# First x tile finished ahead of the second, and a new order of the work on all five engines, in a two-layer graph attention kernel

## The chip, the cores and the metric

The kernel runs on the 8 NeuronCores of one Trainium2 chip. The batch of 16 graphs is cut into 8 pairs, and every core does the same program on its own two graphs; nothing passes between cores. A core has TensorE (PE; PEld is its weight load), VectorE (DVE), ScalarE (ACT), GpSimd (POOL) and SyncE (SP); SP and ACT also issue DMAs here (SPq and ACTq in the rows). The metric is the device time of the slowest core in microseconds (us).

## The reference

Each graph has 1024 nodes with 512 features, x of shape (16, 1024, 512), and an adjacency matrix of 0 and 1. Two graph attention layers of 8 heads with 64 features each run one after the other, each followed by a residual and a layer norm:

```python
def _L0_gnn_ref(h, adj, W_l, W_r, a):
    Wh_l = jax.nn.leaky_relu((h @ W_l).reshape(B, H, N, d), SLOPE)
    Wh_r = jax.nn.leaky_relu((h @ W_r).reshape(B, H, N, d), SLOPE)
    e = Wh_l @ a + jnp.swapaxes(Wh_r @ a, 2, 3)
    att = jax.nn.softmax(jnp.where(adj[:, None, :, :] > 0, e, NEG), axis=-1)
    return jax.nn.elu((att @ Wh_r).reshape(B, N, H * d))

def _L1_gnn_ref(x, adj, W, a1, a2):
    h = jnp.einsum('bnf,hfo->bhno', x, W)
    s1 = jnp.einsum('bhno,ho->bhn', h, a1)
    s2 = jnp.einsum('bhno,ho->bhn', h, a2)
    e = jax.nn.leaky_relu(s1[..., :, None] + s2[..., None, :], negative_slope=ALPHA)
    attn = jax.nn.softmax(jnp.where((adj > 0)[:, None, :, :], e, NEG_INF), axis=-1)
    return concat_heads(jnp.einsum('bhnm,bhmo->bhno', attn, h))

x = _layernorm(x + _L0_gnn_ref(x, adj, L0_gnn_W_l, L0_gnn_W_r, L0_gnn_a))
x = _layernorm(x + _L1_gnn_ref(x, adj, L1_gnn_W, L1_gnn_a1, L1_gnn_a2))
```

(The helper `concat_heads` stands for the transpose and reshape of the reference.) In layer 0 the row term of e is the same for a whole row and falls out of the softmax, so W_l isn't needed.

## The kernel before, in words

**Tiles.** A graph is 8 tiles of 128 nodes. A tile is named (graph, tile): (0,0) to (0,7) and (1,0) to (1,7). Every product that must be exact to fp32 is made of a high and a low part: ScalarE copies the fp32 value to the rounded type (`hi`), VectorE takes the difference (`lo`), and TensorE adds hi x hi, hi x lo and lo x hi in PSUM. This splitting is the stage `split_x` (x tiles, L675 on ScalarE and L874 on VectorE), `load_w0` (L668, L869), `split_w1`, `weigh0` and so on.

**Layer 0.** `first0` projects tiles (0,0) and (0,1) as the weights W_r arrive in four pieces; `project0` does each further tile with twelve matmuls of 512 columns (L1151 to L1153). Tile n's split waits for the projection of tile n-2, because two buffers `xT_hi`, `xT_lo` are used in turn. ScalarE applies the leaky ReLU (`leaky`, L684), GpSimd multiplies with a (`leaky`, L558), VectorE sums (`score`, L887). The maximum over all nodes (`top0`, `turn_top0`, `spread_top0`) goes over TensorE (L1185, L1189) and back, then come the exponentials and the weighted features `xs_sum` (`weigh0`). Meanwhile the adjacency tiles come in through two buffers (`load_adj`, issued by ScalarE, L664), VectorE turns them into 0 and 1 (`mask`, L880, into `at32` for the first graph and `at32b` for the second), and the weights W of layer 1 are loaded by SP (L471), split, turned on TensorE (`turn_w1`, L1167) and multiplied with a1 and a2 (`weigh_w1`, L1175). `sum0` (L1203) multiplies the masks with the weighted features, sixteen sums per graph with three PSUM buffers, each divided on VectorE (`divide0`, L935 and L937). `elu`, `stats0`, `scale0`, `shift0` and `norm0` make the rows of x1, which SP stores to a scratch tensor in HBM (L489) through a ring of four row buffers and loads back in another layout (`load_x1`, L497).

**Layer 1.** `split_x1` turns an x1 tile on TensorE (L1213), alternating between two PSUM buffers, and splits it; `project1` projects it. Then, per unit of one head and half a graph: `spread` broadcasts scores on TensorE (L1259), `gates` (L1034 on VectorE) compares them and masks the result, `sums1` (L1300) and `all1` (L1276) multiply, ScalarE evicts, GpSimd combines and adds to the residual, and the layer norm and the store of the result end the kernel.

**What sets the order.** Nothing is scheduled at run time. `streams` gives for every stage the list of its keys, and the table `ORDER` gives for every engine the order of the stages; `run` walks one engine's list and emits the stage's instructions with its next key. Waits are semaphores inside the stages, so an engine that stands at a wait holds up everything behind it on its own list, DMAs it issues included. The end of `first0` reads:

```python
for k in range(1, KC):
    pe.wait_ge(w0_hi_ready, k + 1)
    for n in range(2):
        pe.matmul(ps_four[:, n, :], xT_hi[n][:, k, :], w0_hi[:, k, :], start=False, stop=False)
        pe.matmul(ps_four[:, n, :], xT_lo[n][:, k, :], w0_hi[:, k, :], start=False, stop=False)
    pe.wait_ge(w0_ready, k + 1)
    for n in range(2):
        mm = pe.matmul(ps_four[:, n, :], xT_hi[n][:, k, :], w0_lo[:, k, :], start=False, stop=(k == KC - 1))
        if k == KC - 1:
            mm.then_inc(projected, 1)
```

## Time and profile before

| | |
|---|---|
| median of 3 runs | 391.53 us (391.39 to 392.83) |
| profiled execution | 390.11 us |
| its span, slowest core (core 6) | 388.4 us |
| spans of the 8 cores | 386.4 to 388.4 us |
| TensorE busy | 370.5 us (95%), 2827 matmuls |
| VectorE busy | 304.7 us (78%) |
| GpSimd busy | 264.8 us (68%) |
| ScalarE busy | 261.1 us (67%) |
| HBM read, written | 25.20 MB, 8.39 MB |
| mean granted TensorE clock, core 6 | 0.988 |

The span is the time from the first to the last instruction of one core; the time of the execution is a little longer. All rows are of core 6, the slowest. A busy share counts the time in which an engine has an instruction in work; matmuls are pipelined, so that one can begin while the one before it ends, and a busy TensorE is not one at its peak. `[1.27 <-DVE xT_lo L874]` at the end of a row means that the engine stood idle for 1.27 us before this instruction and that VectorE's instruction of line 874 ended the wait. Landing times of DMAs are counted from the issue.

### The profile page before, as it was taken

Reading aid. Unit: us, or ns where it says so; the run is one execution under the profiler, and the core shown is the slowest. Engines: PE = TensorE matmul, PEld = TensorE weight load, DVE = VectorE, ACT = ScalarE, POOL = GpSimd, SP = SyncE. Lnnn points to the kernel's source line nnn. Section 1 sums busy time; section 2 is a strip of 40 time slices with the busy share of each in tenths; the row PEclk is TensorE's granted clock in tenths of the full one; section 3 lists DMA queues with packets and bytes.
Section 4 is the critical chain, followed back from the end, with each engine's and each line's share of the span. In section 5 each row is a group of like instructions: output and inputs, shape, how many; then the busy total and the mean of one; then the engine's idle time right before and its main releaser. Section 6 shows DMA issues by size and latency. Waiting matters only on the chain.

```text
span 388.4 us, 7925 instructions; the slowest of 8 cores (386.4 to 388.4 us)
## 1 busy us (share of the span) xinstructions
PE 370.5 (95%) x2827; PEld 356.7 (92%) x2827; DVE 304.7 (78%) x586; ACT 261.1 (67%) x737; POOL 264.8 (68%) x270
## 2 busy tenths in 40 slices
PE   7899999999999999999999999999999999999960
PEld 6688889999999998999999999999999999999960
DVE  2366688998868643248798898999999999898993
ACT  4365254076464664656577788789998988977983
POOL 2425378496835365446549889989999999979662
PEclk9999999999999999999999999999999999999995
DMA  8868957504287626060000000000000600100115
GB/s 210 202 197 225 249 124 233 191 2 149 68 243 246 164 99 166 10 148 16 2 2 2 3 0 3 0 2 3 1 2 29 189 3 2 56 2 1 56 56 162
DMA packets 19899, 34.11 MB, mean 88 GB/s; under 512 B 6034, under 2 KB 6034, under 8 KB 19860
## 3 DMA queue, kind: packets, MB, share of 16 engines
q1 hardware_dynamic: 17556, 25.21, 22.7%
q10 hardware_dynamic: 2304, 8.39, 7.9%
q8 instruction: 23, 0.38, 0.4%
q14 instruction: 16, 0.13, 0.1%
HBM read 25.20 MB, written 8.39 MB: 86 GB/s over the span
## 4 chain that ended last, share of the span: by engine, by line
PE 88%; DMA 3%; ACT 2%; DVE 2%; POOL 2%; issue 1%; SPq 0%; POOLq 0%; ACTq 0%
PE ps_ax L1276 15%; PE ps_four L1300 14%; PE ps_y L1300 14%; PE ps_y L1203 11%; PE ps_ax L1203 5%; PE ps_four L1151 3%; PE ps_four L1152 3%; PE ps_four L1153 3%; PE ps_y L1235 2%; PE ps_y L1234 2%; PE ps_y L1227 2%; PE ps_y L1233 2%; PE ps_y L1229 2%; PE ps_y L1228 2%; PE ps_four L1259 2%; DMA hh<-adjT 1%
## 5 line engine op out<-in xcount | busy, mean ns | idle before, releaser
L1034 DVE SCALAR_TENSOR_TENSOR gate<-ps_four,fac,at 128x512 fp32r<-128x512 f32 x256 | 171.6, 740 | 10.1 <-PE ps_y L1300 8.2
L1276 PE MATMUL ps_ax<-xs,at 128*128 128x260 f32 x512 | 73.5, 286 | 0.0
L1300 PE MATMUL ps_four<-xs,gate 128*128 128x260 f32 x512 | 69.1, 283 | 0.0
L1276 PEld LDWEIGHTS ps_ax<-xs,at 128*128 128x128 f32 x512 | 66.9, 188 | 1.5 <-issue 0.4
L1300 PE MATMUL ps_y<-xs,gate 128*128 128x260 f32 x496 | 66.4, 282 | 0.0
L1300 PEld LDWEIGHTS ps_four<-xs,gate 128*128 128x128 f32 x512 | 65.1, 188 | 0.6 <-DVE gate L1034 0.2
L1300 PEld LDWEIGHTS ps_y<-xs,gate 128*128 128x128 f32 x496 | 62.7, 188 | 0.2
L819 ACT ACTIVATE ax<-ps_ax,fac 128x130 f32<-128x130 f32 x128 | 40.4, 373 | 20.8 <-PE ps_ax L1276 20.6
L620 POOL TENSOR_TENSOR xs<-xw,xs 128x1040 fp32r<-128x1040 f32 x16 | 35.9, 2242 | 16.2 <-ACT xs L804 16.2
L634 POOL TENSOR_TENSOR ev<-ev 128x520 f32<-128x520 f32 (+1 forms) x32 | 34.8, 1088 | 10.5 <-ACT ev L840 10.4
L637 POOL TENSOR_TENSOR ev<-ev,ax 128x520 f32<-128x520 f32 (+1 forms) x32 | 37.9, 1186 | 5.4 <-ACT ax L819 1.3
L856 ACT ACTIVATE ev<-ev,rden 128x64 f32<-128x64 f32 x124 | 32.7, 346 | 3.0 <-DVE rden L1069 2.9
L579 POOL TENSOR_TENSOR x_res<-x_res,rows_in 128x512 f32<-128x512 f32 x16 | 21.5, 1352 | 17.5 <-DMA x_res<-x 16.2
L566 POOL TENSOR_TENSOR xw<-wh,frp 128x520 f32<-128x520 f32 x16 | 19.8, 1249 | 18.7 <-ACT frp L707 11.7
L558 POOL TENSOR_TENSOR rows_in<-wh,a_bc 128x512 f32<-128x512 f32 x16 | 21.4, 1356 | 16.1 <-ACT wh L684 8.8
L732 ACT ACTIVATE x_res<-x_res,nbias,rstd 128x512 f32<-128x512 f32 x31 | 23.6, 811 | 12.8 <-DVE nbias L971 12.8
L651 POOL TENSOR_TENSOR x_res<-x_res,ev 128x256 f32<-128x256 f32 (+1 forms) x32 | 23.0, 726 | 8.6 <-ACT ev L856 8.6
L614 POOL TENSOR_TENSOR xw<-hh,p 128x780 f32<-128x780 f32 x16 | 24.4, 1522 | 5.6 <-ACT p L770 4.6
L675 ACT ACTIVATE xT_hi<-hh 128x512 fp32r<-128x512 f32 x16 | 10.1, 630 | 24.9 <-PE ps_four L1153 13.1
L874 DVE TENSOR_TENSOR xT_lo<-hh,xT_hi 128x512 fp32r<-128x512 f32 x16 | 13.0, 812 | 15.2 <-ACT xT_hi L675 15.1
L837 ACT ACTIVATE ev<-ps_four,fac 128x130 f32<-128x130 f32 x64 | 21.6, 373 | 3.6 <-PE ps_four L1300 3.0
L1151 PE MATMUL ps_four<-w,xT_hi 128*128 128x512 f32 x56 | 22.7, 406 | 1.3 <-DVE xT_lo L874 1.3
(181 smaller groups left out, 826.6 us busy)
## 6 DMA issues: line engine op xcount, KB each, us to landing
hh<-adjT ACTq DMA_DIRECT2D x16, 512.0 KB, 5.2
x_res<-x_scratch SPq DMA_DIRECT2D x24, 256.0 KB, 5.5
hh<-xT SPq DMA_DIRECT2D x16, 256.0 KB, 5.2
x_res<-x SPq DMA_DIRECT2D x16, 256.0 KB, 5.1
x_scratch<-x_res SPq DMA_DIRECT2D x16, 256.0 KB, 2.2
out<-x_res SPq DMA_DIRECT2D x16, 256.0 KB, 2.2
x_res<-W_r SPq DMA_DIRECT2D x4, 256.0 KB, 6.0
x_res<-W SPq DMA_DIRECT2D x4, 256.0 KB, 6.7
```

Source lines behind the costliest of these rows:

```text
L614: pool.tensor_tensor(xw[:, 0:S, :, :], hh[b][:, 0:S, h, :].unsqueeze(2).broadcast_to([P, S, 2, C]), p12[b][:, 0:S, :, h].unsqueeze(3).broa ...
L620: pool.tensor_tensor(xs[:, n % Q, :, 1:4:2, :], xw[:, :, :, :], xs[:, n % Q, :, 0:4:2, :].bitcast(F32), ALU.subtract).then_inc(xs_ready, 1)
L634: pool.tensor_tensor(e[:, :, 0:2, :], e[:, :, 0:2, :], e[:, :, 2:4, :], ALU.add).then_inc(ev2_ready, 1)
L637: pool.tensor_tensor(e[:, :, 0:2, :], e[:, :, 0:2, :], ax[n // 2 % 2][:, 0:tiles(m), head, :, :], ALU.add).then_inc(ax_added, 1)
L732: act.activation(r, r, ACT.Identity, scale=rstd[i][:, c:c + 1], bias=nbias[i][:, c:c + 1]).then_inc(normed, 1)
L819: ins = act.activation(ax[j % 2][:, i, e, :, :], ps_ax[:, e * 2 * C:(e + 1) * 2 * C].rearrange("p (a c) -> p a c", a=2), ACT.Copy, scale=f ...
L856: ins = act.activation(e[:, i, 3, 0:d], e[:, i, 2, 0:d], ACT.Copy, scale=rden[m % EV][:, i:i + 1])
L1034: ins = dve.scalar_tensor_tensor(out=gate[m % 2][:, u, :], in0=ps_b[m % 2], scalar=fac[b][:, 0, u, h:h + 1], in1=at32[:, u, half * NH:(hal ...
L1151: pe.matmul(y, hi[:, k, :], w0_hi[:, k, :], start=(k == 0), stop=False)
L1203: mm = pe.matmul(ps_sum[s % 3][:, 0:Q * C], at0[b][:, j, c * P:(c + 1) * P], xs0[:, j, part, g * Q:(g + 1) * Q, :], start=(j == 0 and part ...
L1276: mm = pe.matmul(ps_ax[:, 0:4 * C], at32[:, u, c * P:(c + 1) * P], xs[:, s:s + 2, u, 2:4, :].rearrange("p s a c -> p s (a c)"), start=(u = ...
L1300: mm = pe.matmul(gated_sum(M)[:, 0:4 * C], gate[m % 2][:, u, i * P:(i + 1) * P], xs[:, (b * H + h) % Q, u, :, :].rearrange("p a c -> p (a ...
```

## The change

The change has two parts. In `first0`, the three remaining pieces of the first x tile and of the second are done in another sequence: (tile, piece) (0,1), (1,1), (0,2), (0,3), (1,2), (1,3), each with its three matmuls, where before each piece was done for both tiles. And the table `ORDER` has new lists for all five engines. The stages, their keys, their instructions and their waits are the same; each stage still meets its keys in the same sequence. Of the table the first line of TensorE's list stands here:

```diff
     "tensor": (
-        "first0 project0*3 turn_w1*2 project0 turn_w1*2 turn_a project0*4 weigh_w1 project0 turn_top0 weigh_w1 "
...
+        "first0 project0*2 turn_w1*2 project0*2 turn_a turn_w1 project0 turn_w1 project0*3 weigh_w1*2 turn_top0 project0 "
...
-                for k in range(1, KC):
+                for n, k in ((0, 1), (1, 1), (0, 2), (0, 3), (1, 2), (1, 3)):
+                    hi, lo, y = xT_hi[n], xT_lo[n], ps_four[:, n, :]
                     pe.wait_ge(w0_hi_ready, k + 1)
-                    for n in range(2):
-                        pe.matmul(ps_four[:, n, :], xT_hi[n][:, k, :], w0_hi[:, k, :], start=False, stop=False)
-                        pe.matmul(ps_four[:, n, :], xT_lo[n][:, k, :], w0_hi[:, k, :], start=False, stop=False)
+                    pe.matmul(y, hi[:, k, :], w0_hi[:, k, :], start=False, stop=False)
+                    pe.matmul(y, lo[:, k, :], w0_hi[:, k, :], start=False, stop=False)
                     pe.wait_ge(w0_ready, k + 1)
-                    for n in range(2):
-                        mm = pe.matmul(ps_four[:, n, :], xT_hi[n][:, k, :], w0_lo[:, k, :], start=False, stop=(k == KC - 1))
-                        if k == KC - 1:
-                            mm.then_inc(projected, 1)
+                    mm = pe.matmul(y, hi[:, k, :], w0_lo[:, k, :], start=False, stop=(k == KC - 1))
+                    if k == KC - 1:
+                        mm.then_inc(projected, 1)
```

The other lists move whole stages past each other. On SP, W is loaded after five x tiles instead of six, and the stores of x1 rows and the loads of x rows go in pairs instead of fours. On ScalarE, the first adjacency tile is loaded after the fifth x tile's split instead of the third's, and the head selector (`pick`), for which SP's first loads of x rows wait, goes from behind the fourth split to behind the load of the second graph's fifth adjacency tile. In the new file the lines after the table have other numbers, three or four higher.

TensorE, in `first0`, after the second tile's first piece; hi0 and lo0 are the parts of the first x tile, hi1 and lo1 of the second. Before:

```order
L1117 MATMUL ps_xt<-ident 128x128 x8
L1136 MATMUL ps_four<-w0,xT_hi0 128x512
L1137 MATMUL ps_four<-w0,xT_lo0 128x512
L1136 MATMUL ps_four<-w0,xT_hi1 128x512
L1137 MATMUL ps_four<-w0,xT_lo1 128x512
L1140 MATMUL ps_four<-w0,xT_hi0 128x512
L1140 MATMUL ps_four<-w0,xT_hi1 128x512
```

Now:

```order
L1121 MATMUL ps_xt<-ident 128x128 x8
L1140 MATMUL ps_four<-w0,xT_hi0 128x512
L1141 MATMUL ps_four<-w0,xT_lo0 128x512
L1143 MATMUL ps_four<-w0,xT_hi0 128x512
L1140 MATMUL ps_four<-w0,xT_hi1 128x512
L1141 MATMUL ps_four<-w0,xT_lo1 128x512
L1143 MATMUL ps_four<-w0,xT_hi1 128x512
L1140 MATMUL ps_four<-w0,xT_hi0 128x512
```

Before, these six come three times over, and the first tile's last matmul is the seventeenth; now its last is the twelfth, and six of the second tile follow it.

VectorE, while the last tiles of the second graph are projected; at32 is a mask of the first graph (raw tile in hh0), xT_lo0 and xT_lo1 the low parts of x tiles, xs_sum the low part of weighted features, top_one and top_diag the maximum, frp the scores. Before, from the mask (0,5) on:

```order
L880 TENSOR_SCALAR at32<-hh0 128x1024
L874 TENSOR_TENSOR xT_lo1<-hh0,xT_hi1 128x512
L907 TENSOR_REDUCE top_one<-ps_xt 8x1
L909 TENSOR_SCALAR top_diag<-ident,top_one 8x8
L874 TENSOR_TENSOR xT_lo0<-hh0,xT_hi0 128x512
L919 TENSOR_TENSOR frp<-frp,ps_xt 128x64
L880 TENSOR_SCALAR at32<-hh0 128x1024
L925 TENSOR_TENSOR xs_sum<-xw,xs_sum 128x8x65
```

Now, from the mask (0,3) on:

```order
L884 TENSOR_SCALAR at32<-hh0 128x1024
L911 TENSOR_REDUCE top_one<-ps_xt 8x1
L913 TENSOR_SCALAR top_diag<-ident,top_one 8x8
L878 TENSOR_TENSOR xT_lo1<-hh0,xT_hi1 128x512
L923 TENSOR_TENSOR frp<-frp,ps_xt 128x64
L884 TENSOR_SCALAR at32<-hh0 128x1024 x2
L878 TENSOR_TENSOR xT_lo0<-hh0,xT_hi0 128x512
L878 TENSOR_TENSOR xT_lo1<-hh0,xT_hi1 128x512
L929 TENSOR_TENSOR xs_sum<-xw,xs_sum 128x8x65
```

The maximum now comes two masks earlier, and masks (0,4) and (0,5) stand directly ahead of the low parts of tiles (1,4) and (1,5).

TensorE, at the end of layer 0 and the start of layer 1; L1203 and L1206 are the adjacency sums of the second graph, L1213 and L1216 turned x1 tiles of the first graph, L1227 and L1230 the first matmul of layer 1's projection. Before:

```order
L1203 MATMUL ps_ax<-xs_sum,at32b 128x260 x16
L1213 MATMUL ps_xt<-ident,x_res 128x128 x4
L1203 MATMUL ps_y<-xs_sum,at32b 128x260 x32
L1213 MATMUL ps_four<-ident,x_res 128x128 x4
L1213 MATMUL ps_xt<-ident,x_res 128x128 x4
L1227 MATMUL ps_y<-w1,xT_hi0 128x256
```

Now:

```order
L1206 MATMUL ps_ax<-xs_sum,at32b 128x260 x16
L1216 MATMUL ps_xt<-ident,x_res 128x128 x4
L1216 MATMUL ps_four<-ident,x_res 128x128 x4
L1206 MATMUL ps_y<-xs_sum,at32b 128x260 x32
L1216 MATMUL ps_xt<-ident,x_res 128x128 x4
L1216 MATMUL ps_four<-ident,x_res 128x128 x4
L1230 MATMUL ps_y<-w1,xT_hi0 128x256
```

Two turned tiles instead of one stand ahead of the last two adjacency sums, and four instead of three ahead of the first projection.

## Rows read from the trace of the kernel before

**Rows 1.** Stages: us, busy us (instructions) of PE, PEld, DVE, ACT, POOL; clock; DMA share; GB/s

```profile
0.00:14.30 14.30, 11.95 (x51) 9.37 (x51) 3.89 (x6) 4.98 (x8) 5.23 (x18) 1.00 0.85 221
14.30:58.80 44.50, 42.91 (x213) 35.50 (x213) 29.78 (x43) 21.38 (x37) 20.48 (x17) 1.00 0.76 197
58.80:119.70 60.90, 60.90 (x498) 60.38 (x497) 49.99 (x124) 29.10 (x50) 41.28 (x39) 1.00 0.51 150
119.70:180.50 60.80, 59.95 (x494) 59.08 (x493) 32.14 (x70) 36.89 (x98) 29.19 (x29) 1.00 0.43 124
180.50:375.40 194.90, 194.81 (x1578) 192.33 (x1576) 182.29 (x319) 163.45 (x535) 164.15 (x162) 1.00 0.06 20
375.40:388.40 13.00, 0.00 (x0) 0.00 (x0) 6.61 (x28) 5.34 (x11) 4.46 (x10) 0.64 0.42 121
```

**Rows 2.** Timeline of the start: start us, duration us, engine, line, tiles, releaser

```profile
9.85 0.48 PE L1136 MATMUL ps_four<-w,xT_hi 128*128 128x512 f32 x1
...
13.65 0.63 PE L1140 MATMUL ps_four<-w,xT_hi 128*128 128x512 f32 x2
14.14 0.63 ACT L675 ACTIVATE xT_hi<-hh 128x512 fp32r<-128x512 f32 x1 [4.19 <-PE ps_four L1140]
...
14.80 0.69 DVE L874 TENSOR_TENSOR xT_lo<-hh,xT_hi 128x512 fp32r<-128x512 f32 x1 [3.97 <-ACT xT_hi L675]
...
15.55 0.50 PE L1151 MATMUL ps_four<-w,xT_hi 128*128 128x512 f32 x1 [1.27 <-DVE xT_lo L874]
```

**Rows 3.** The third x tile's transfer (L467), issued at 3.6 us: landing

```profile
DMA to landing us min/median/max: 8.5/8.5/8.5
```

**Rows 4.** Chain that ended last: two turns of W, a weighing, two sums

```profile
24.21 0.87 PE ps_y L1167 x8
...
48.70 0.80 PE ps_ax L1175 x8
...
67.40 3.81 PE ps_y L1203 x32
```

**Rows 5.** Landing of the last W transfer (issued 14.29) and seventh x tile (15.91)

```profile
DMA to landing us min/median/max: 7.8/7.8/7.8
...
DMA to landing us min/median/max: 6.8/6.8/6.8
```

**Rows 6.** Timeline of SP: the issue of W

```profile
9.05 6.01 SPq L471 DMA_DIRECT2D x_res<-W  x4
```

**Rows 7.** Timeline at 43 to 46 us: a mask, and TensorE's wait

```profile
43.62 0.69 DVE L880 TENSOR_SCALAR at<-hh 128x1024 fp32r<-128x1024 int32 x1 [0.86 <-DMA hh<-adjT]
...
45.41 0.39 PE L1189 MATMUL ps_xt<-top_diag,ones_sq 128*128 128x8 f32 x2 [0.34 <-DVE top_diag L909]
```

**Rows 8.** Groups from 14.3 to 58.8 us: busy us, mean ns, idle before

```profile
L558 POOL TENSOR_TENSOR rows_in<-wh,a_bc 128x512 f32<-128x512 f32 x10 | 13.2, 1331 | 15.8 <-ACT wh L684 8.8 <-DVE frp L887 6.8
...
L887 DVE TENSOR_REDUCE frp<-rows_in 128x8 f32<-128x512 f32 x9 | 5.9, 678 | 0.5 <-POOL rows_in L558 0.5
```

**Rows 9.** Adjacency transfers (L664): landing, all sixteen, then those of 58.5 and 60.0

```profile
DMA to landing us min/median/max: 3.7/5.2/6.8
...
DMA to landing us min/median/max: 6.1/6.1/6.1
```

**Rows 10.** The second x1 tile's transfer with its landing, and TensorE's first turned tiles

```profile
L497 SPq DMA_DIRECT2D x_res<-x_scratch x1: 432/432/432, 112.6 to 112.6; - x1
...
DMA to landing us min/median/max: 8.1/8.1/8.1
...
119.49 0.60 PE L1213 MATMUL ps_xt<-ident,x_res 128*128 128x128 f32 x4
...
123.74 0.60 PE L1213 MATMUL ps_four<-ident,x_res 128*128 128x128 f32 x4
```

**Rows 11.** Timeline at 152 us: a low part, and TensorE's wait for the maximum

```profile
152.23 0.67 DVE L982 TENSOR_TENSOR xT_lo<-ps_xt,xT_hi 128x512 fp32r<-128x512 f32 x1
...
152.36 0.39 PE L1189 MATMUL ps_ax<-top_diag,ones_sq 128*128 128x8 f32 x2 [0.63 <-DVE top_diag L909]
```

More of the change, by code:

```diff
@@ L21 @@
     "tensor": (
[14 rows of a table removed]
-    "scalar": (
-        "load_w0 split_x*2 load_w0*3 split_x leaky load_adj split_x pick split_x load_adj leaky split_x leaky split_w1 "
-        "turn_w1*2 split_x*2 load_adj leaky*2 load_adj leaky*2 split_x*2 load_adj turn_w1*2 split_x leaky load_adj*2 "
-        "split_x load_adj split_x spread_top0 load_adj weigh0 leaky split_x leaky weigh0*2 split_x low_w1 weigh0 leaky*2 "
[18 rows of a table removed]
-    "vector": (
-        "load_w0 split_x*2 load_w0*3 split_x*4 score*2 split_w1 split_x mask split_x mask score*2 split_x mask split_x "
-        "mask score turn_a score split_x mask score*2 top0 mask split_x turn_top0 split_x spread_top0 mask weigh0 mask "
[13 rows of a table removed]
-    "gpsimd": (
[8 rows of a table removed]
[15 rows of a table added]
+    "scalar": (
+        "load_w0 split_x*2 load_w0*3 split_x*3 load_adj leaky*2 split_w1 split_x leaky*3 turn_w1*2 split_x load_adj*2 "
+        "split_x leaky turn_w1*2 split_x*2 load_adj leaky load_adj split_x leaky split_x load_adj spread_top0 split_x "
+        "load_adj*2 leaky split_x weigh0 low_w1 weigh0 leaky load_adj split_x weigh0 leaky load_adj weigh0 load_adj "
[19 rows of a table added]
+    "vector": (
+        "load_w0 split_x*2 load_w0*3 split_x*4 score split_w1 mask split_x score split_x turn_a score*3 split_x score "
+        "mask*2 split_x*2 score*2 top0 mask turn_top0 split_x spread_top0 mask*2 split_x*2 weigh0 mask low_w1 weigh0 "
+        "split_x mask score weigh0*2 mask*2 score split_x weigh0 mask weigh0 mask divide0 score divide0 score mask weigh0 "
[12 rows of a table added]
+    "gpsimd": (
[9 rows of a table added]
     "sync": (
-        "load_w0 load_xt*2 load_w0*3 load_xt*4 load_w1 load_xt*10 load_rows*4 store_x1*4 load_rows*4 store_x1*4 "
-        "load_rows*4 load_x1*8 store_x1*4 load_rows*4 store_x1*4 load_x1*6 load_residual*2 load_x1*2 load_residual*2 "
-        "store1*4 load_residual*4 store1*12 "),
[4 rows of a table added]
 }
```

110 rows, old and new, of the table ORDER are left out of this document.

## The prediction

> **What bounds the kernel now.** The table by stage comes first [rows 1]: TensorE is idle for 2.35 us before 14.3, for 1.59 between 14.3 and 58.8, not at all in the first adjacency sums, for 0.85 between 119.7 and 180.5, for 0.09 in the whole of layer 1's attention, and then the kernel runs 13.0 us without a matmul. So the time is TensorE's start, a fixed amount of matmul work, a few short waits, and the tail. A new order can win only in those waits or in the tail, and lose wherever it makes a new wait; the other engines count only where TensorE stands behind them. The timeline then shows the longest wait that is not the very beginning [rows 2]: the eighteen matmuls that finish the first two x tiles end at 13.65 + 0.63 = 14.28, ScalarE starts to split the third tile only then (14.14, released by TensorE), VectorE takes the low part from 14.80, and TensorE starts again at 15.55 after 1.27 us idle.
>
> **The change, part by part.** Durations are of the profiled execution: 388.4 us of span, 390.11 us in all, 1.42 below the median of the runs shown (391.53). The sum is made in microseconds against 390.11 and then put on the median.
>
> *First tile ahead.* The eighteen matmuls stay; the first of them ends at 9.85 + 0.48 = 10.33, the last at 14.28, so one follows another after 3.95 / 17 = 0.232 [rows 2], and a projection of twelve takes 2.79. Before, the first tile's last one is the seventeenth (14.05); now it is the twelfth: 10.33 + 11 x 0.232 = 12.88. ScalarE starts 0.09 after it as before (12.97), the split takes 0.63, VectorE's part 0.69, with 0.1 of hand-over in all: 14.39 instead of 15.55, a gain of 1.16. The third x tile must have landed by 12.97. Its transfer took 8.5 us from its issue at 3.6 [rows 3]: 12.1, so 0.9 is spare. Bounds: 0 if it lands over 2 us later, 1.27 if the wait goes whole.
>
> *The W transfers ahead of the sixth x tile.* They are issued on SP after five x tiles now, not six. TensorE turns W after two projections instead of three: 14.39 + 2 x 2.79 = 19.97, where before it was 24.21 [rows 4]. The last W transfer was issued at 14.29 and took 7.8 us [rows 5]: 22.1, too late by 2.1. Two things bring it forward: 256 KB of x no longer ahead of it, 1.2 us at the start's 221 GB/s [rows 1]; and the first adjacency tile (512 KB), which went out at 14.25 beside it and now goes behind the split of the fifth tile, and so behind the third tile's projection (14.39 + 2.79): up to 2.4 us. That gives 18.5 to 20.9, a wait between 0 and 0.9; I take 0.2, near the early end, since both things help. The sixth x tile now stands behind W, where the seventh stood: that one, issued at 15.91, landed 6.8 later at 22.7 [rows 5], less 1.2 at least is 21.5, and it is wanted at 19.97 + 0.87 + 2.79 - 1.45 = 22.2. Hidden.
>
> Against this part speaks a rule of the Trainium skill (DMA: Bandwidth & Descriptors, Specifications, with Queues, rings and completion order): pieces under 512 B don't move at line rate, and each DMA engine takes one issuer's descriptors in ring order. W comes in pieces of 256 B, so by the rule the slow transfer now holds up an x tile. The rows show SP busy for 6.0 us with the issue of this 1 MB [rows 6], which is slow. By the rule W would take the late end, 20.9, and the sum would be 0.7 worse.
>
> *The wait at 45 us.* TensorE stood 0.34 there for the maximum of the scores, which stood on VectorE behind a mask that itself waited for an adjacency transfer [rows 7]. In the new order the mask between is an earlier one, (0,3), and only that. The way of the maximum: the projection of tile (0,7) ends at 33.2, of (1,0) at 36.0; ScalarE splits (1,2) (0.63) and then releases the leaky tile (about as long), GpSimd takes 1.33, the score 0.68 [rows 8], the maximum some 0.2: 39.6. The transfer of (0,3) goes out after 33.2 too and is there by then, so its mask ends at 40.3, just before TensorE turns the maximum at 40.4, and the next step on TensorE comes only one projection later. Gain 0.3 (0 to 0.34). Late next is what follows.
>
> *Masks ahead of other VectorE work.* Mask (0,5) now stands ahead of the low parts of (1,4) and (1,5), and masks (1,2), (1,3) ahead of the first two divisions. Two buffers hold the raw tiles, so tile k+2 goes out when mask k is done. From mask (0,3) at 40.3: tile (0,5) takes 5.2, the median [rows 9], and its mask 0.69 [rows 7], so 46.3 and the low part 47.1. TensorE wants it after ten projections (27.9), four turns (1.74) and four weighings (3.2) [rows 4], and some 0.9 of short steps: 14.39 + 33.7 = 48.1. Covered by 1.0. Further on, mask (0,7) ends at 52.3, (1,1) at 58.3, (1,3) at 64.7, the first division at 65.3; TensorE starts the adjacency sums at 48.1 + 3 x 2.79 = 56.5 and wants that division for its fourth sum, three sums of 1.92 [rows 4] and a projection later: 65.1. So the wait is 0.2 + 4 x (d - 5.2) for transfers of d us: nothing at 3.7, the shortest, 3.8 at 6.1 as two of them took beside the rows of x [rows 9]. Those rows now leave only after ScalarE has made the head selector, which is moved far back, behind the fifth adjacency tile of the second graph, so I take d a little under the median: 0.1.
>
> *The reload between the layers.* Two x1 tiles are turned on TensorE before the last two sums, where one was (119.49 and 123.74 [rows 10]). The second took 8.1 us from its issue at 112.6 to landing [rows 10]. Now it is wanted at about 119.0. If it goes out as before and takes as long, it lands at 120.7: 1.8 of wait. But two rows of x are ahead of it now instead of four, 512 KB or 2.4 us at the rate above: 118.3. I take 0.2 (0 to 1.8).
>
> *The maximum at 151 us.* TensorE stood 0.63 there [rows 11]. The new order puts another turned tile into the gap, but that tile's PSUM buffer is free only when VectorE has done the low part that starts at 152.23 [rows 11]; VectorE now does it first, at about 151.95, and then the maximum. TensorE comes to the projection 0.45 later with 0.44 more work done. 0 (-0.6 to +0.6).
>
> *Attention and tail.* In attention TensorE is never idle [rows 1], and what the others wait for there is TensorE, so a start 1 us earlier moves everything. In the tail VectorE is the busiest, 6.61 us in 28 instructions [rows 1], the same 28 now; one reciprocal moves behind the last gates, and a scale moves ahead of two additions. 0 (-0.4 to +0.4). Where else instructions pass each other, TensorE's queue is full before and I cost it at nothing.
>
> Sum: -1.16 + 0.2 - 0.3 + 0.1 + 0.2 = -0.96, so 389.1 for that execution and 391.5 - 1.0 = 390.5 for the median.
>
> **The rivals.**
> 1. *The gain is lost again.* The front comes early, but the reload between the layers ends when it did, since its stores and loads are a chain of their own. For it: the second x1 tile's 8.1 us. Against it: stores and loads now go in pairs, so that fewer rows stand ahead. At 1.8 instead of 0.2 the sum is +0.64: 392.2 at worst, 391.5 when it just eats the gain; I write 391.8.
> 2. *Slower: masks hold up the divisions.* Place: VectorE's queue, masks (0,5) to (1,3). Price 0.2 + 4 x (d - 5.2); it takes the whole gain from d = 5.45. At 6.1 it costs 3.8, which is 3.7 over the term taken: 394.3. For it: 5.2 is the median of all sixteen, so half of them took longer. Against it: with the rows of x gone from 55 us, little else moves there.
> 3. *More goes.* All bounds on the good side: -1.27 - 0.34 - 0.63 - 0.4 = -2.64: 388.9. For it: each of these waits is on an engine with idle time. Against it: every buffer that comes free sooner asks for a transfer while the DMA engines are 76 to 85% busy [rows 1].
> 4. *The change doesn't do what it says:* the third tile lands after 15 us and its split waits for x instead of TensorE; then the first term is 0 and the time 391.7. Against it: 12.1 [rows 3].
>
> **How the numbers follow.** Forecast 390.5 with 0.53 (its own range 389.6 to 391.3); rivals 1 and 4 together 0.22, rival 2 0.11, rival 3 0.14. A measurement of this kernel can tell about 0.5%, 1.96 us, from no change: faster is below 389.57, slower above 393.49. Faster: rival 3 and an edge of the forecast, 0.14 + 0.06 = 0.20. Slower: most of rival 2 and a little of rival 1, 0.09. Within: 0.71. The range goes from rival 3 to halfway into rival 2, 388.8 to 393.0.
>
> **What would show it.** In the new profile TensorE starts the third tile's projection near 14.4 with an idle of about 0.1, not 1.3. It begins the first adjacency sums (58.8 before) by 57.6, turns the first tile of layer 1 (119.49 before) near 118.5, begins layer 1's sums (180.5 before) near 179.5, and the tail stays 13 us. Wrong would be: idle time of TensorE released by the W tiles near 20 us, by a low part behind a mask near 47, by a division near 65, or by x1 near 119.

## The result and the profile after

The changed kernel took 400.22 us (median of six, 399.29 to 402.43), the one before in the same runs 391.68 us: a ratio of 1.0219 (95% interval 1.0195 to 1.0243), 8.5 us slower. The forecast was 390.5 us with a range of 388.8 to 393.0, and slower had a chance of 0.09: the prediction was wrong. (In some executions here the cores of one die run at a lower granted clock and take some per cent longer; the ratios leave these out.) In the profiled execution the cores came out far apart, where those of before lay within 2 us of each other:

```profile
core 0: 391.6 us, clock 0.989
...
core 3: 394.8 us, clock 0.983
...
core 7: 398.1 us, clock 0.974
```

Core 0 had the full clock in every stage up to the tail, as core 6 had before [rows 1], so it shows what the order alone does. Its stages, in the columns of [rows 1]:

```profile
0.00:14.20 14.20, 12.22 (x51) 9.37 (x51) 4.76 (x7) 5.70 (x8) 4.94 (x18) 1.00 0.88 217
14.20:57.60 43.40, 42.51 (x213) 35.18 (x212) 29.95 (x42) 19.23 (x34) 20.24 (x15) 1.00 0.67 193
57.60:124.30 66.70, 62.13 (x496) 60.73 (x495) 57.11 (x126) 30.62 (x52) 47.99 (x46) 1.00 0.46 146
124.30:185.10 60.80, 59.82 (x495) 59.20 (x494) 31.87 (x66) 35.12 (x93) 25.77 (x24) 1.00 0.37 117
185.10:379.60 194.50, 194.37 (x1578) 192.23 (x1577) 181.85 (x321) 163.44 (x539) 163.84 (x161) 1.00 0.06 20
379.60:391.60 12.00, 0.03 (x1) 0.00 (x0) 6.49 (x28) 6.04 (x12) 4.39 (x10) 0.65 0.41 153
```

On this core the first sum comes 1.1 us early (57.60 against 58.68 on core 6 of before); over the eight cores it comes at 56.5 to 59.4 us, before at 57.3 to 58.7, which in the mean is no gain (58.0 against 58.1). Attention and tail are a little shorter, and one stage carries the whole loss: layer 0's adjacency sums take 66.7 us instead of 60.9 [rows 1], with TensorE idle for 4.6 where it was idle for nothing, and 1.2 us longer busy (62.13 against 60.90). All of it lies between the first graph's first sum (57.60) and the second graph's (97.23): 39.63 us, on core 6 of before 33.77 (58.68 to 92.45). I call this **the stretch** from here on. TensorE's waits behind 14 us on core 0 (engine, line, what it waited for: us in all, times, longest):

```profile
PE ps_four L1154 <- DVE xT_lo L878: 1.9, 2, 1.0
PE ps_ax L1206 <- DVE x_res L941: 1.8, 1, 1.8
PE ps_y L1206 <- DVE x_res L941: 1.7, 1, 1.7
PE ps_xt L1216 <- DVE xT_lo L986: 1.0, 1, 1.0
```

Of the first row 0.9 is at 15 us. Three waits stand in the stretch: 1.0 for the low part of tile (1,7) near 62 us, 1.8 for the third division near 72, 1.7 for the first graph's fourteenth division near 96. All three end with VectorE; ahead of the first, VectorE itself stood idle for 1.09 us for a score that GpSimd delivered late. The timeline of core 0, first VectorE, then GpSimd (start us, duration us, engine, line, tiles, idle before and releaser):

```profile
60.95 0.69 DVE L891 TENSOR_REDUCE frp<-rows_in 128x8 f32<-128x512 f32 x1 [1.09 <-POOL rows_in L562]
61.55 1.03 DVE L878 TENSOR_TENSOR xT_lo<-hh,xT_hi 128x512 fp32r<-128x512 f32 x1
62.51 0.69 DVE L929 TENSOR_TENSOR xs_sum<-xw,xs_sum 128x520 fp32r<-128x520 f32 x1
63.12 0.68 DVE L884 TENSOR_SCALAR at32b<-hh 128x1024 fp32r<-128x1024 int32 x1
63.72 1.55 DVE L929 TENSOR_TENSOR xs_sum<-xw,xs_sum 128x520 fp32r<-128x520 f32 x1
65.19 1.69 DVE L884 TENSOR_SCALAR at32b<-hh 128x1024 fp32r<-128x1024 int32 x1
66.80 0.17 DVE L939 RECIPROCAL rden<-ps_y 128x4 f32<-128x4 f32 x1
...
69.08 1.57 DVE L884 TENSOR_SCALAR at32b<-hh 128x1024 fp32r<-128x1024 int32 x1
70.58 1.68 DVE L929 TENSOR_TENSOR xs_sum<-xw,xs_sum 128x520 fp32r<-128x520 f32 x1
...
72.97 0.42 DVE L941 TENSOR_TENSOR x_res<-ps_ax,rden 128x256 f32<-128x256 f32 x1
...
93.88 1.24 DVE L975 SCALAR_TENSOR_TENSOR nbias<-mv,rstd 128x2 f32<-128x2 f32 x1
```

```profile
61.00 1.04 POOL L575 TENSOR_SCALAR at<-at32b 128x1024 uint8<-128x1024 f32 x1
63.35 1.37 POOL L570 TENSOR_TENSOR xw<-wh,frp 128x520 f32<-128x520 f32 x1 [1.30 <-DVE xs_sum L929]
64.68 3.26 POOL L562 TENSOR_TENSOR rows_in<-wh,a_bc 128x512 f32<-128x512 f32 x2
...
68.91 2.79 POOL L562 TENSOR_TENSOR rows_in<-wh,a_bc 128x512 f32<-128x512 f32 x2
...
93.82 1.29 POOL L583 TENSOR_TENSOR x_res<-x_res,rows_in 128x512 f32<-128x512 f32 x1
```

A mask or a weighing takes 0.68 or 0.69 us when GpSimd stands still, and up to 1.69 when it begins while GpSimd is in work: the weighing at 63.72 begins beside GpSimd's instruction of 63.35 and ends at 65.27, 0.55 after that one (64.72), nearly the 0.69 of a run by itself; the low part at 61.55 ends 0.54 after GpSimd's instruction of 61.00, the weighing at 70.58 ends 0.56 after the pair of 68.91. The mask at 63.12 began ahead of GpSimd's next instruction and took 0.68. No releaser stands at these rows, since the time is lost inside the instruction. It is enough for the waits: between 61.5 us and the third division (72.97) five such instructions took 4.1 us more than by themselves, and TensorE waited 1.8; between 88 and 95 us two weighings and a shift took 2.1 more, and TensorE waited 1.7 for the fourteenth division behind them. The Trainium skill (SBUF — State Buffer, Who interferes with whom) says that VectorE shares a pair of ports with GpSimd, that whoever comes first has it for the whole instruction, and that what contends is a VectorE instruction in a two-port mode, or one with two SBUF inputs against a GpSimd instruction that reads SBUF. By that rule low parts and weighings (two SBUF inputs) suffer, and masks if they run in a two-port mode, and scores (one input) and divisions (from PSUM) don't; the trace agrees, with 0.67 to 0.69 for the seven scores of this stretch and 0.42 to 0.43 for the divisions' products, beside GpSimd or not.

What it costs in the stretch, by VectorE's groups in it (instruction count, busy us, mean ns). Before, core 6:

```profile
L880 DVE TENSOR_SCALAR at32b<-hh 128x1024 fp32r<-128x1024 int32 x7 | 6.2, 880 | 0.9 <-DMA hh<-adjT 0.7
L925 DVE TENSOR_TENSOR xs_sum<-xw,xs_sum 128x520 fp32r<-128x520 f32 x8 | 5.3, 691 | 0.0
...
L971 DVE SCALAR_TENSOR_TENSOR nbias<-mv,rstd 128x2 f32<-128x2 f32 x2 | 0.3, 156 | 0.2 <-POOL rstd L592 0.2
```

After, core 0:

```profile
L884 DVE TENSOR_SCALAR at32b<-hh 128x1024 fp32r<-128x1024 int32 x8 | 8.7, 1091 | 0.3 <-DMA hh<-adjT 0.3
L929 DVE TENSOR_TENSOR xs_sum<-xw,xs_sum 128x520 fp32r<-128x520 f32 x8 | 8.6, 1072 | 0.0
L975 DVE SCALAR_TENSOR_TENSOR nbias<-mv,rstd 128x2 f32<-128x2 f32 x1 | 1.2, 1240 | 0.0
```

Eight weighings at 1.07 us instead of 0.69 are 3.0 more, one shift of 2 columns 1.1, and the masks up to 1.9 (8 x 0.40 over 0.69 now, 7 x 0.19 before): 4 to 6 us of VectorE's time. Core 6 has the shortest masks of before; on its other cores their mean is 928 to 1112 ns, with the same stretch. So the masks had long lost time beside GpSimd, and what is new on every core is the weighings: 691 to 693 ns on all eight cores before, 1063 to 1074 now. VectorE is busy in the stretch for 34.8 to 35.6 us now, before for 29.9 to 31.3: that is more than the whole stretch of before, 33.8.

The slower cores add two things. On cores 1, 2, 3 and 5 the granted clock fell behind the 1.8 us wait, on core 2 to the 1.2 GHz level from 73 to 76 us (0.50), on the others to means between that and the 2.4 GHz level (columns of [rows 1]; core 3, then core 0, which waited as long):

```profile
73.00:76.00 3.00, 2.20 (x12) 2.20 (x13) 2.90 (x9) 0.00 (x0) 2.33 (x2) 0.75 0.82 300
76.00:84.00 8.00, 8.00 (x61) 8.00 (x61) 4.83 (x16) 1.81 (x4) 1.06 (x1) 0.88 0.13 28
```

```profile
76.00:84.00 8.00, 8.00 (x69) 8.00 (x68) 6.20 (x18) 3.57 (x7) 1.85 (x2) 1.00 0.22 66
```

That is 0.25 x 2.2 + 0.12 x 8 = 1.5 us of the time in which TensorE was busy, and the stretch is 41.1 us on core 3; on the four cores it is 41.1 to 41.7, on the other four 39.6 to 40.2. And cores 3, 5 and 7 wait 1.2 to 1.7 us for x1 near 127 us. Core 7 has a clock of 0.94 after that, but cores 4 to 7, one die, all show 0.81 to 0.83 from 20 to 28 us and 0.92 to 0.95 from 135 to 160, cores 4 and 6 without any wait for x1: a lower clock of the whole die, whose cause no run here shows. For core 7 the difference to core 6 of before is +0.2 up to the sums, +8.1 in them (69.0 against 60.9: the stretch 6.4, x1 1.6), +2.8 in the projections (63.6 against 60.8; cores 4 and 6 have 1.0 to 1.2 of that too), -0.3 in attention and -1.1 in the tail: 9.7, as its span has it (398.1 - 388.4).

### The profile page after: what moved, and what is told of

It reads as the page before. It is cut to its first block and busy times, and to the rows that moved or that the text cites. A ratio compares the mean times of both kernels' runs of the same rounds, so it can differ in the third digit from the quotient of the medians.

```text
span 398.1 us, 7925 instructions; the slowest of 8 cores (391.6 to 398.1 us)
## 1 busy us (share of the span) xinstructions
PE 374.7 (94%) x2827; PEld 360.4 (91%) x2827; DVE 313.8 (79%) x586; ACT 260.2 (65%) x737; POOL 266.4 (67%) x270
## 5 line engine op out<-in xcount | busy, mean ns | idle before, releaser
L638 POOL TENSOR_TENSOR ev<-ev 128x520 f32<-128x520 f32 (+1 forms) x32 | 34.8, 1089 | 6.0 <-ACT ev L844 6.0
L562 POOL TENSOR_TENSOR rows_in<-wh,a_bc 128x512 f32<-128x512 f32 x16 | 23.1, 1454 | 16.3 <-ACT wh L688 9.8
L736 ACT ACTIVATE x_res<-x_res,nbias,rstd 128x512 f32<-128x512 f32 x31 | 24.4, 818 | 10.4 <-DVE nbias L975 10.2
L1206 PE MATMUL ps_y<-xs_sum,at32b 128*128 128x260 f32 x176 | 23.7, 295 | 1.7 <-DVE x_res L941 1.7
L1206 PEld LDWEIGHTS ps_y<-xs_sum,at32b 128*128 128x128 f32 x176 | 23.1, 200 | 1.9 <-issue 1.9
```

Of the source, the lines that this page charges most:

```text
L638: pool.tensor_tensor(e[:, :, 0:2, :], e[:, :, 0:2, :], e[:, :, 2:4, :], ALU.add).then_inc(ev2_ready, 1)
L736: act.activation(r, r, ACT.Identity, scale=rstd[i][:, c:c + 1], bias=nbias[i][:, c:c + 1]).then_inc(normed, 1)
L1206: mm = pe.matmul(ps_sum[s % 3][:, 0:Q * C], at0[b][:, j, c * P:(c + 1) * P], xs0[:, j, part, g * Q:(g + 1) * Q, :], start=(j == 0 and part ...
```

## The experiments

The lists can't be swapped one engine at a time, since an engine would then stand at a wait for something that another does only behind a wait for it. Several runs are therefore spliced: a list runs up to a stage in one order, and what is left follows in the other.

**The first part of the change alone** (`first0` as in the diff above, all lists as before).

> The kernel before with only first0's six pieces in the new sequence; all five lists as before. Theory (the first part of the change is a gain by itself, the loss sits in the lists): TensorE begins the third tile's projection 0.7 to 1.2 us earlier, nothing behind it changes, 390.5 us (-0.3%). Rival (the earlier start is itself what upsets the rest, by asking for transfers sooner or by the clock): over 393 us, with a wait near 63 or 73 us on TensorE.

390.44 us against 391.01, ratio 0.9984 (0.9971 to 0.9998). It is the one run that beats both kernels, by 0.6 us. Core 3, TensorE's first tiles and then its waits:

```profile
13.71 0.39 PE L1139 MATMUL ps_four<-w,xT_hi 128*128 128x512 f32 x1
14.23 0.50 PE L1150 MATMUL ps_four<-w,xT_hi 128*128 128x512 f32 x1
```

```profile
PE ps_xt L1184 <- DVE top_in L915: 1.4, 1, 1.4
...
PE ps_y L1166 <- DMA x_res<-W: 0.6, 1, 0.6
PE ps_xt L1188 <- DVE top_diag L909: 0.5, 1, 0.5
```

The 1.27 us of [rows 2] are 0.1 now, and at most 0.35 on any core. What was won there is lost again on some cores, here for W and for the maximum: in the profiled execution the first sums begin at 56.3 to 61.4 us, in the mean no earlier than before. So the first part is a small gain at best, and the loss sits in the lists.

**Which part of the lists.** New lists up to the first turned x1 tile and old ones behind; the reverse; and the changed kernel with the old layer 0 lists on three engines:

```diff
+def spliced(first, then, stage):
+    head = first[:first.index(stage)]
+    rest = list(then)
+    for s in head:
+        rest.remove(s)
+    return head + rest
```

The stage is the first `split_x1` on TensorE, ScalarE and VectorE, `weigh1` on GpSimd and `load_x1` on SP.

> New first0 and the new lists up to the first turned x1 tile (on SP up to the first load of x1, on GpSimd up to the first weighing of layer 1); from there the lists as before. Theory (the loss of 8.7 us sits wholly in layer 0, between the first and the second graph's adjacency sums, 6 us of it by the trace): 398 to 401 us, and that stretch takes 39.6 us on TensorE instead of 33.8. Rival (part of the loss comes from the new order behind layer 0: the reload, the maximum near 163 us, the clock): below 396 us.

> New first0, the lists of before up to the first turned x1 tile, and the new lists behind it. Theory (new attention lists are a little better: 194.5 us of attention sums instead of 194.8, 0.7 less in the second graph's projections): 389.5 to 390.5 us. Rival (the new back needs the new front, or the reload stalls by itself): 392 us or more, with TensorE idle near 119 us for x1.

> The changed kernel, but with the layer 0 part of VectorE's, GpSimd's and ScalarE's lists as before; TensorE's and SP's are the new ones. Theory (the loss sits in the order of the three engines that mask, weigh and divide): the stretch from the first to the second graph's adjacency sums is back at 34 us and the time at 390 to 392 us. Rival (TensorE's own list or W ahead of the sixth x tile is to blame): 396 us or more.

The new front alone: 398.03 us, 1.0176 (1.0155 to 1.0197); its stretch on core 0 is 39.66. The new back with the old front: 392.36, 1.0033 (1.0018 to 1.0048), with stretches of 33.7 to 34.1, attention at 194.4 to 194.8, and on every core a wait of 1.2 to 1.3 us for a low part in layer 1's projections that costs more than attention gives; the range on record was missed. With three old lists the stretch is back (core 0):

```profile
62.48:96.25 33.77, 33.77 (x272) 33.24 (x271) 31.19 (x72) 14.67 (x26) 24.97 (x23) 1.00 0.42 133
```

on all eight cores within 0.1, with the new lists of TensorE and SP. On most cores TensorE comes to it 1.7 to 5.7 us later here, which would hide late work of the others, but on core 5 the first sum begins at 58.3 us as before, and the stretch is as short. So the 6 us come from the order of VectorE, GpSimd and ScalarE. The time was still 399.73 us: half of what I expected of this run missed, since the mixture waits elsewhere (W and x tiles near 20 to 30 us, the maximum, up to 3.1 us for x1). VectorE's groups on core 0 fit: its weighings have a mean of 692 ns here, its masks 1089. The masks lost time beside GpSimd in the good order too; the new order makes the weighings lose as well.

**Is it the place of the divisions in VectorE's list?** Three local edits of the changed kernel, in runs 1 to 3 (the numbers behind the engine say in which; the third run's move of the norm isn't shown):

```diff
 scalar (1, 3)
-load_adj weigh0 load_adj weigh0 leaky weigh0 split_x load_adj*2
+load_adj weigh0 split_x load_adj weigh0 leaky weigh0 load_adj*2
 vector (1, 3)
-weigh0*2 mask*2 score split_x weigh0 mask
+weigh0*2 split_x mask*2 score weigh0 mask
 vector (2, 3)
-score split_x weigh0 mask weigh0 mask divide0 score divide0 score mask weigh0 score divide0 score divide0*2 weigh0 score
+score split_x divide0*2 weigh0 mask weigh0 mask score*2 divide0 mask weigh0 score divide0*2 score weigh0 score
```

> The changed kernel with the split of tile (1,7) moved ahead on ScalarE (in front of the load of the second graph's third adjacency tile) and on VectorE (behind the low part of the first graph's fourth weighing, in front of masks (1,0), (1,1)). Theory (VectorE has too much queued ahead of the divisions from 52 to 100 us, so that a wait taken away there only makes the next longer): the 1.3 us wait of TensorE at 63 us goes, the wait for the third division grows from 1.8 to about 3 us, and the stretch from the first to the second graph's sums stays at 39 to 40 us. Rival (three separate mishaps in the list): the stretch falls by 1.3 us.

> The changed kernel with the first five divisions moved ahead in VectorE's list: the first two in front of the fifth weighing, the third in front of mask (1,4), the fourth and fifth behind the next score. Theory (the order of VectorE's list sets these waits): TensorE's 1.8 us wait for the third division goes; the masks and weighings that come later then hold up the second graph, so the wait at its first sums grows from 1.7 us to 2.5 or more, and the stretch shrinks by only about 1 us, to 38.5. Rival (what is moved back has slack): the stretch falls by the full 1.8 us or more, to 37.8. Rival (transfers of the masks set the pace): no change.

> The changed kernel with the split of tile (1,7) moved ahead, the first five divisions moved ahead, and the norm work of the first graph (one pair of statistics, one shift) put behind its fourteenth division. Theory (VectorE's list alone makes the waits): the stretch is 34 to 36 us, TensorE has no wait over 0.5 us between 58 and 100 us, the granted clock isn't lowered behind 73 us on any core, and the time is 394 to 396 us. Rival (VectorE has more work time in this stretch than before, since it stands beside GpSimd more often, whatever its own order): the stretch stays above 37.5 us, 397 us or more.

With the split earlier the stretch is 39.9 to 40.5 us (397.37 in the one execution): the wait for the split's low part went, the one for the third division fell to 1.1, and another of 2.0 came for a division ahead of it, much as the theory had it. With the divisions ahead it is 40.5 to 41.1, worse (400.1 in the one execution), and theory and rivals all missed; the wait for the third division went, one of 1.2 for the fourth came, and the maximum of the second graph was late as well (core 0):

```profile
PE ps_y L1207 <- DVE x_res L942: 2.9, 2, 1.7
PE ps_xt L1189 <- DVE top_in L920: 1.6, 1, 1.6
PE ps_four L1155 <- DVE xT_lo L879: 1.5, 1, 1.5
```

With both and the norm moved it is 38.2 to 39.7, and the time 399.09 (1.0209, 1.0182 to 1.0236): the rival's number. So the theory on record, that VectorE's order alone makes the waits, fell for this order; others weren't tried. What is put ahead here makes something else late behind it: VectorE is busy for 32.3 to 36.5 us in these three runs, and the stretch of before has 33.8.

**VectorE beside GpSimd.** The changed kernel with GpSimd's instructions cut to 8 columns, on the second graph's leaky tiles, then on the weighings too; and once with the leaky ones split, 8 columns for the score and 56 for nobody (cuts of the code; the same cut in the weighings and the spare tile aren't shown). All three leave columns out of the scores, so their results are not those of the reference:

```diff
+                m = d if b == 0 else 8
-                pool.tensor_tensor(wh_a[n % 2], wh[:, j, :, 0:d], a_bc[:, :].unsqueeze(1).broadcast_to([P, T, d]),
+                pool.tensor_tensor(wh_a[n % 2][:, :, 0:m], wh[:, j, :, 0:m], a_bc[:, 0:m].unsqueeze(1).broadcast_to([P, T, m]),
                                    ALU.mult).then_inc(wh_a_ready, 1)
+                if b == 1:                                   # the third run only
+                    pool.wait_ge(spare_done, j)
+                    pool.tensor_tensor(spare, wh[:, j, :, m:d], a_bc[:, m:d].unsqueeze(1).broadcast_to([P, T, d - m]), ALU.mult
+                                       ).then_inc(spare_done, 1)
```

> The changed kernel, but GpSimd's eight multiplications of the second graph's leaky tiles take 8 of 64 columns only (56 columns of each aren't computed). Theory (VectorE's masks, weighings and low parts take up to 1.6 us instead of 0.69 while GpSimd has an instruction in work; the new lists lay more of them beside each other, which costs VectorE some 10 us in the stretch between the two graphs' sums instead of 4): with less GpSimd work beside it, VectorE's masks and weighings lose about 4 us less, and the stretch takes 36 to 37 us instead of 39.6 to 41. Rival (the order of VectorE's list alone): the same instructions still stand ahead of the divisions, 39 us or more. Rival (GpSimd's scores come too late): only the wait for the split of tile (1,7) goes, 38.3 us.

> As the one with less GpSimd work in the leaky tiles, and also GpSimd's multiplications of the weighed features take 8 of 65 columns from the third on (the rest isn't computed). Theory (time lost beside GpSimd): the means of VectorE's masks and weighings come near 0.7 us, the stretch to 34 to 35 us, with the lists as changed. Rival (order of the list alone): 38 us or more.

> The changed kernel, but GpSimd's eight multiplications of the second graph's leaky tiles are cut in two: 8 columns first, which release the score, and then the other 56 into a tile that nobody reads (these columns are missing from the scores). So the scores are free early, as with less GpSimd work, but GpSimd is as long at work beside VectorE as in the changed kernel. Theory (VectorE loses time while GpSimd works): VectorE's masks, weighings and low parts lose about 9 to 10 us in the stretch and it takes 39 us or more. Rival (GpSimd's scores came too late, and the long masks did no harm): the stretch takes 36 to 37.4 us as with less GpSimd work.

The stretch on core 0, in this order (columns of [rows 1]; the pair ahead of the clock is GpSimd's busy time):

```profile
58.04:94.07 36.03, 34.30 (x273) 33.36 (x271) 31.68 (x69) 15.59 (x27) 21.86 (x24) 1.00 0.41 123
```

```profile
56.69:91.75 35.06, 34.15 (x273) 33.43 (x271) 29.95 (x68) 15.07 (x28) 13.45 (x22) 1.00 0.43 125
```

```profile
56.58:95.27 38.69, 35.19 (x273) 33.62 (x271) 34.54 (x69) 15.59 (x27) 31.05 (x32) 1.00 0.39 120
```

Over the eight cores: 36.0 to 37.4, 34.8 to 35.1, and 38.1 to 38.7 us, where the changed kernel has 39.6 to 41.7; the times, one execution each, are 393.14, 391.90 and 397.14 us. The stretches of the first two came as the theory had them. The lists are the new ones in all three, divisions behind masks included. VectorE's busy time falls with GpSimd's, from 34.9 to 31.7 and 29.95 us, the value of before, and the weighings' mean from 1072 to 942 and 804 ns. In the first run the wait for the third division is gone on every core and the 1.7 us for the fourteenth stay; in the second 0.9 of those are left; in the third the third division is 1.0 to 1.1 late again. The third run parts two causes: scores that are free early, with GpSimd as long in work, give back about 1 us (39.6 to 40.2 on the cores with the full clock, 38.5 in the mean of this run), though VectorE is 0.7 us less busy there too (34.4 against 35.1 in the mean). With that work gone it is 2 more (36.6 in the mean), and without most of the weighings' work another 1.7 (34.9). I expected 39 or more in the third run; so the late scores may have a share, the smaller one. What GpSimd's own weighings gain by starting sooner isn't parted from the time lost beside it; that VectorE's instructions are the longer ones is seen in the third run too, where its weighings have a longer mean than in the changed kernel:

```profile
L936 DVE TENSOR_TENSOR xs_sum<-xw,xs_sum 128x520 fp32r<-128x520 f32 x8 | 9.6, 1197 | 0.0
```

**SP's order, and what the order of before leaves.** The changed kernel with SP's list as before:

> The changed kernel with SP's list as before (W after six x tiles; stores of x1 and loads of x in fours). Theory (the wait for x1 near 127 us, 0.6 to 1.9 us on three of eight cores, comes from SP's new order, which lets only two rows of x run ahead): no such wait over 0.3 us on any core; the stretch between the graphs' first sums stays at 39.6 to 41.5 us. Rival (it comes from the late norms of the first graph, on VectorE): the wait is there on as many cores or more. And W: turned after two projections but issued after six x tiles, a wait for W of 1 to 3 us near 20 us.

The profiled execution took 415 us, its cores 406 to 414. The theory missed: the x1 wait is on all eight cores, 3.5 us and more. The rival asked for just that, but a new wait of 3.8 to 5.4 us came near 115 as well, so the run doesn't show the rival's cause (core 7; TensorE, and then GpSimd from 100 to 125 us):

```profile
PE ps_y L1206 <- DVE hp L941: 5.4, 1, 5.4
PE ps_xt L1216 <- DMA x_res<-x_scratch: 3.9, 2, 3.5
```

```profile
POOL x_res L583 <- DMA x_res<-x: 6.3, 1, 6.3
```

In fours, the loads of rows of x stand behind four stores on SP, and the norms of the new lists come in pairs: SP's new order belongs to the other four. For W, TensorE waits 0.4 us on one core only, where 1 to 3 were expected. What makes x1 late in the changed kernel, on three cores of eight, stays open.

Five runs took parts of the change into the old order or mended its waits: W after five x tiles, with the late lists (`load_xt*3 load_w1 load_xt*11` on SP); two masks moved behind the maximum; these and the late lists; and TensorE's list around layer 1's maximum, alone and with the masks:

```diff
 tensor
-split_x1 project1*2 split_x1 turn_top1 spread_top1 split_x1 project1 rows1 split_x1*2 project1*2 split_x1
+split_x1 project1 split_x1 project1 split_x1 project1 turn_top1 split_x1 spread_top1 split_x1 project1 rows1 project1 split_x1
 vector (masks)
-score top0 mask split_x turn_top0 split_x spread_top0 mask weigh0 mask weigh0 split_x*2 score
+score top0 split_x turn_top0 split_x spread_top0 mask*2 weigh0*2 split_x mask split_x score
```

> The kernel before with three parts of the change: the new sequence in first0, on SP the W transfers after five x tiles instead of six, and the new lists from layer 1's first attention sums on (on ScalarE from the first eviction, on VectorE from the first gate, on GpSimd from the first combination, on SP from the first residual). Theory (these parts are worth something by themselves; W in time takes the W waits out of the run with first0 alone): third tile's projection at 14.2 us, no wait for W near 20 us on any core, attention sums 194.5 us, 389.0 to 390.0 us, faster than with first0 alone. Rival (the W transfers then hold up the x tiles): a wait of TensorE for the low part of an x tile near 25 us, 391 us or more.

> The kernel before with the new sequence in first0 and two masks moved: on VectorE mask (0,5) behind the maximum's spreading and mask (0,7) behind the split of tile (1,5); on ScalarE the load of the first graph's eighth adjacency tile behind the spreading too. Theory (in the run with first0 alone, part of its 1.2 us was lost again on four of eight cores in TensorE's waits for the maximum near 44 us): these waits go, 389.5 to 390.2 us. Rival (masks later hold up the first sums): a wait near 58 us, 391 us or more.

> The run with first0 and the two masks moved, and the new lists of TensorE, ScalarE, VectorE and GpSimd from layer 1's first attention sums on; SP's list stays as before. Theory (the late lists are worth 0.3 to 0.5 us in the attention sums; their loss in the combined run before came from SP's order of the x1 loads): 389.0 to 389.8 us, and no wait for x1 near 171 us. Rival (the late lists don't fit the old front): 391 us or more.

> The kernel before with the new sequence in first0 and TensorE's list changed around the maximum of layer 1: the first x1 tile of the second graph is turned ahead of the first graph's last projection, the second one and a projection come ahead of the maximum, two more turned tiles and a projection stand between its steps; on ScalarE and VectorE the splits follow. Theory (TensorE's 1.1 us lost near 152 us is a matter of the order, other work is there to fill it): no wait over 0.3 us there, 389.0 to 389.8 us. Rival (the first x1 tile of the second graph hasn't landed when it's turned earlier): a wait for x1 near 150 us instead, 390.5 us.

> The run with the maximum behind a projection, and also the two masks moved behind the maximum of layer 0. Theory (both maxima cost TensorE only waits): 388.8 to 389.5 us. Rival (cores that start late by their first transfers set the time, whatever is gained behind): 390 us or more.

W ahead, with the late lists: 1.0197 (1.0169 to 1.0225). On cores 1, 3 and 5 an x tile that now stands behind W comes 2.6 to 3.3 us late, and on all eight cores x1 comes 3.5 to 4.2 us late (core 3; SP's timeline, TensorE's timeline, TensorE's waits):

```profile
6.59 8.77 SPq L473 DMA_DIRECT2D x_res<-W  x4
```

```profile
26.70 0.80 PE L1152 MATMUL ps_four<-w,xT_hi 128*128 128x512 f32 x1 [3.06 <-DVE xT_lo L876]
```

```profile
PE ps_four L1214 <- DMA x_res<-x_scratch: 3.5, 1, 3.5
```

The x tile is what the prediction weighed against this part, and there it didn't show: the issue of W kept SP busy for 8.8 us here (6.7 on core 0 of the changed kernel), and the tile behind it paid. The masks moved: 0.9992 (0.9974 to 1.0009); the waits for the maximum went but for 0.2 us on one core, and W is 3.8 us late on another. With the late lists but SP's as before: 1.0000 (0.9981 to 1.002); x1 is 1.1 late on one core and no more than 0.4 on the others, so the 3.5 us of the run before belong to SP's late list or to W. No gain over `first0` alone. The maximum behind a projection: 1.0127 (1.0103 to 1.0151), since x1 isn't there when it is turned earlier (1.0 to 4.0 us on every core), as the rival said, and a projection then waits 1.7 us for ScalarE on every core, which neither had (core 7):

```profile
PE ps_xt L1214 <- DMA x_res<-x_scratch: 2.8, 2, 2.1
PE ps_y L1228 <- ACT hh L755: 1.7, 1, 1.7
```

Both together: 1.016 (1.0118 to 1.0203), with x1 1.6 to 3.4 us late on every core.

## Why the prediction was wrong, step by step

*What bounds the kernel.* That TensorE was the bound, and that an order loses by new waits, held; the clock came on top. But I read VectorE as an engine with spare time. In the first adjacency sums it was busy for 49.99 of 60.9 us [rows 1], and in the stretch for 29.9 to 31.3 of 33.8 over the eight cores: 2.6 to 3.9 us to spare, where the new order takes 4.6 more in the mean.

*First tile ahead.* Right at its place: the gain of 1.16 is there in the run with `first0` alone (0.1 idle on core 3). In the changed kernel core 0 keeps 0.4 of it (TensorE starts 0.9 behind `first0`'s end; 0 to 0.95 over the cores), for the low part takes longer beside GpSimd there already. By the first sums nothing of it is left in the mean of the cores, in either run.

*W ahead.* No wait for W near 20 us on any core: better than the 0.2 taken. With the old lists an x tile behind W cost about 3 us on three of eight cores, so the step is shown for this order only.

*The wait at 45 us.* It went, as forecast.

*Masks ahead of other VectorE work.* **This step failed.** Its term was 0.2 + 4 x (d - 5.2), taken as 0.1, with the transfers' time d as the only thing that could go wrong; what it stood for cost core 0 three waits of 4.5 us and 5.9 us in the stretch. The transfers were quick: 3.9 us in the median on core 0, and 3.5 to 5.0 for the seven issued between 41 and 60 us, so by the term there was nothing to pay. (Its own rows give less than it says: 40.3 + 4 x (5.2 + 0.69) is 63.9 for mask (1,3), not 64.7.) No wait came for a low part near 47 or for the first division: that one ended 9.8 us behind the first sum (67.43 - 57.60) where I had 8.8, and TensorE's fourth sum began at 67.48 without a wait. Late were the low part of (1,7), the third division and the fourteenth. The term gave each mask its 0.69 of [rows 7] and the other instructions theirs; what stands beside GpSimd takes up to 1.69. The trace of before had it: the masks' mean over this stretch is 880 ns there, not 690. I also followed VectorE's queue only to the first division and counted the weighings, scores and norms behind it at nothing.

*Rival 2* had the place (VectorE's queue ahead of the divisions) and the sign, and 394.3 as its time; its mechanism, slow transfers, is not what happened, and its price (2.8 over the median of before) was a third of the loss. Had the time come out near 394, it would have been luck.

*The reload between the layers.* Nothing on five cores, 1.2 to 1.7 us on three: inside the bounds of 0 to 1.8, with 0.2 taken. On the slowest core it was 1.6. Why it came on these three stays open.

*The maximum at 151 us, attention and tail.* TensorE waits 1.0 us for a low part where it waited for the maximum; that is inside the bounds. On core 0 attention is 0.2 shorter than it was there and the tail 0.3, a little past the 0.4 allowed, to the good.

*Not in the prediction at all:* that behind a wait of TensorE of nearly 2 us the clock fell as well (about 1.5 us on four of eight cores), that a die's clock was lower without a wait, and that the slowest of eight cores collects what chance does to each.

## What to carry to other kernels

Before work is moved on VectorE or GpSimd, lay the two engines' timelines over each other: a duration read from one place doesn't hold where the neighbour is in work, and the loss has no releaser, only a longer instruction. Compare the mean of a group in the stretch with its shortest instance. An order of five engines is one thing: of the six mixtures of the two orders run here none was faster than the kernel before, and one took longer than either.

## What the runs showed of the hardware

A VectorE instruction on 2 columns took 1.24 us instead of 0.16: it began at 93.88, inside GpSimd's addition of 93.82 to 95.11, and ended at 95.12, so what made it long was the neighbour's instruction and not its own 2 columns. GpSimd loses too: its leaky multiplications take 1.19 us (the one at 68.91, which began ahead of VectorE's mask) to 1.64 (the one at 59.28, which began inside a mask of VectorE). And equal waits of TensorE (1.8 us near 72) lowered the granted clock behind them on four cores and left it at 1.00 on the other four.
